# Layer 1 of a two-layer GNN and mixture-of-experts kernel: residual added per expert tile, result scattered to the output

### Which function is being tuned?

```python
def _L1_ffn_ref(x, gate_w, w1, w2, w3, sw1, sw2):
    xf = x.reshape(-1, D)
    logits = xf @ gate_w.T
    wts, idx = jax.lax.top_k(logits, K)          # K = 1, E = 8, D = 512, I = 256
    wts = jax.nn.softmax(wts, axis=-1)
    comb = jnp.einsum('nke,nk->ne', jax.nn.one_hot(idx, E, dtype=xf.dtype), wts)
    h = jax.nn.silu(jnp.einsum('nd,eid->nei', xf, w1)) * jnp.einsum('nd,eid->nei', xf, w3)
    y = jnp.einsum('nei,edi->nd', h * comb[:, :, None], w2)
    y = y + jax.nn.gelu(xf @ sw1.T, approximate=False) @ sw2.T
    return y.reshape(x.shape)
...
    x = x + _L1_ffn_ref(_layernorm(x, axis=-1)[None], ...)[0]
    return x
```

### Which lines change?

`sorted_out` and the gather behind the tile loop are gone. `xres` (after the shared network's sum) and the token numbers are scattered by GpSimd into the sorted order, to `sorted_res` and `sorted_tok`. For each tile SyncE loads the sorted residual rows and the 128 token numbers, VectorE adds the residual to the tile's result in `ob`, two iterations behind the products, and GpSimd scatters the 128 sums to the output by token number; rows that hold no token have the number 1024 and are dropped. All 15 tiles of `sorted_res` are zeroed at the start, where 7 of `sorted_out` were. Declarations of semaphores are left out here.

```diff
-ZEROED = 16 * (2 + T1 + T1 - TS)
+ZEROED = 16 * (2 + T1 + T1)
...
-    sorted_out = nc.dram_tensor("sorted_out", [T1 * P, D], F32, kind="Internal").ap()
+    sorted_res = nc.dram_tensor("sorted_res", [T1 * P, D], F32, kind="Internal").ap()
+    sorted_tok = nc.dram_tensor("sorted_tok", [T1 * P, 1], U32, kind="Internal").ap()
...
+        tok_i = sb("tok_i", [P, NT], U32)
+        tok_1 = sb("tok_1", [P, T1], U32)
...
-            for t in range(TS, T1):
-                sp.dma_start(sorted_out[t * P:(t + 1) * P, :], zeros[:, 0:D]).then_inc(zeroed, 16)
+            for t in range(T1):
+                sp.dma_start(sorted_res[t * P:(t + 1) * P, :], zeros[:, 0:D]).then_inc(zeroed, 16)
+            sp.wait_ge(tok_far, 1)
+            sp.dma_start(sorted_tok.rearrange("(p t) o -> p (t o)", t=T1), tok_1[:]).then_inc(tok_filled, 16)
...
                 sp.dma_start(xg[t % 2][:, 0:D], sorted_in[t * P:(t + 1) * P, :]).then_inc(x1_ready[t % 2], 16)
 
-            for t in range(T1):
-                if_used(sp, used, t, lambda: tile_rows(t))
+            def residual(t):
+                return xg[2 + t % 2][:, 0:D]
+
+            def tile_residual(t):
+                if t >= 2:
+                    sp.wait_ge(res_added, t - 1)
+                sp.dma_start(residual(t), sorted_res[t * P:(t + 1) * P, :]).then_inc(res_ready[t % 2], 16)
+                sp.dma_start(tok_1[:, t:t + 1], sorted_tok[t * P:(t + 1) * P, :]).then_inc(res_ready[t % 2], 16)
+
+            for t in range(T1 + 2):
+                if t < T1:
+                    if_used(sp, used, t, lambda: tile_rows(t))
 
                 for later in ((2, 3) if t == 1 else (t + 1,) if 3 <= t < T1 - 1 else ()):
                     if_used(sp, used, later, lambda: tile_weights(later))
-
-            for i in range(NT):
-                sp.wait_ge(out_ready, i + 1)
-                sp.dma_start(out[i * P:(i + 1) * P, :], xres[:, i, :]).then_inc(out_done, 16)
-            sp.wait_ge(out_done, 16 * NT)
+                if t == 2:
+                    sp.wait_ge(scattered_tok, 16 * NT)
+                    sp.wait_ge(scattered_res, 16 * NT)
+                if t >= 2:
+                    if_used(sp, used, t - 2, lambda: tile_residual(t - 2))
...
+            pool.iota(tok_i[:], pattern=[[P, NT]], base=0, channel_multiplier=1)
+            pool.memset(tok_1[:], N).then_inc(tok_far, 1)
...
             for i in range(NT):
                 pool.indirect_dma_start(sorted_in, bass.IndirectOffsetOnAxis(d1i[:, i:i + 1], 0), xn[:, i, :], None,
                                         bounds_check=T1 * P - 1, oob_is_err=False).then_inc(scattered1, 16)
-            for u in range(2):
-                pool.wait_ge(y1_stored[u], 16 * ((T1 + 1 - u) // 2))
-            for i in range(NT):
-                j = NT * TOP + i
-                pool.wait_ge(gat_used, j - 7)
-                pool.indirect_dma_start(gathered(j), None, sorted_out, bass.IndirectOffsetOnAxis(d1i[:, i:i + 1], 0),
-                                        bounds_check=T1 * P - 1, oob_is_err=False).then_inc(gat_ready[j % 8], 16)
+            pool.wait_ge(tok_filled, 16)
+            for i in range(NT):
+                pool.indirect_dma_start(sorted_tok, bass.IndirectOffsetOnAxis(d1i[:, i:i + 1], 0), tok_i[:, i:i + 1], None,
+                                        bounds_check=T1 * P - 1, oob_is_err=False).then_inc(scattered_tok, 16)
+            for i in range(NT):
+                pool.wait_ge(s2_evac, i + 1)
+                pool.indirect_dma_start(sorted_res, bass.IndirectOffsetOnAxis(d1i[:, i:i + 1], 0), xres[:, i, :], None,
+                                        bounds_check=T1 * P - 1, oob_is_err=False).then_inc(scattered_res, 16)
+
+            def write_out(t):
+                u = t % OS
+                pool.wait_ge(res_added, t + 1)
+                pool.indirect_dma_start(out, bass.IndirectOffsetOnAxis(tok_1[:, t:t + 1], 0), ob[u][:, 0:D], None,
+                                        bounds_check=N - 1, oob_is_err=False).then_inc(out_written[u], 16)
+
+                pool.wait_ge(out_written[u], 16 * (t // OS + 1))
+
+            pool.wait_ge(t1_ready, 1)
+            used = tiles_used(pool)
+            for t in range(T1):
+                if_used(pool, used, t, lambda: write_out(t))
...
             def tile_out(t):
-                u, e = t % 2, E0 + t
-                sc.wait_ge(dn_done, e + 1)
-                if t >= 2:
-
-                    sc.wait_ge(y1_stored[u], 16 * (t // 2))
+                u = t % OS
+                sc.wait_ge(dn_done, E0 + t + 1)
+                if t >= OS:
+
+                    sc.wait_ge(out_written[u], 16 * (t // OS))
                 copy(ob[u][:, 0:D], ps[:, 6, :]).then_inc(y_copied, 1)
-                sc.wait_ge(y_copied, t + 1)
-                nc.scalar.dma_start(sorted_out[t * P:(t + 1) * P, :], ob[u][:, 0:D]).then_inc(y1_stored[u], 16)
...
-                if t >= TS:
-                    with sc.If(used < t + 1):
-
-                        sc.sem_inc(y1_stored[t % 2], 16)
...
+            def add_residual(t):
+                rows_ = ob[t % OS][:, 0:D]
+                ve.wait_ge(res_ready[t % 2], 32 * (t // 2 + 1))
+                ve.wait_ge(y_copied, t + 1)
+                v.tensor_tensor(rows_, rows_, xg[2 + t % 2][:, 0:D], ALU.add).then_inc(res_added, 1)
+
             ve.wait_ge(t1_ready, 1)
             used = tiles_used(ve)
             xt_evacuate(0, E0, None)
             xt_evacuate(1, E0 + 1, None)
             multiply(0, E0, None)
-            for t in range(T1):
+            for t in range(T1 + 2):
                 if t < T1 - 1:
                     if_used(ve, used, t + 1, lambda: multiply((t + 1) % 2, E0 + t + 1, None))
                 if t < T1 - 2:
                     if_used(ve, used, t + 2, lambda: xt_evacuate(t % 2, E0 + t + 2, None))
-            ve.wait_ge(s2_evac, NT)
-            for i in range(NT):
-                j = NT * TOP + i
-                ve.wait_ge(gat_ready[j % 8], 16 * (j // 8 + 1))
-                v.tensor_tensor(xres[:, i, :], xres[:, i, :], gathered(j), ALU.add).then_inc(out_ready, 1)
-                ve.wait_ge(out_ready, i + 1)
-                v.tensor_copy(red[:, 5, 0:1], red[:, 0, 0:1]).then_inc(gat_used, 1)
+                if t >= 2:
+                    if_used(ve, used, t - 2, lambda: add_residual(t - 2))
```

More of the change, by code:

```diff
@@ L231, in build @@
         o_stored = [sem(f"o_stored{u}") for u in range(OS)]
+        res_ready, res_added = [sem(f"res_ready{u}") for u in range(2)], sem("res_added")
+        scattered_tok, scattered_res, tok_far, tok_filled = [
+            sem(n) for n in ("scattered_tok", "scattered_res", "tok_far", "tok_filled")]
+        out_written = [sem(f"out_written{u}") for u in range(OS)]
         gat_ready = [sem(f"gat_ready{u}") for u in range(8)]
@@ L238, in build @@
         scattered1, x1_ready = sem("scattered1"), [sem(f"x1_ready{u}") for u in range(2)]
-        y1_stored = [sem(f"y1_stored{u}") for u in range(2)]
-        out_ready, out_done = sem("out_ready"), sem("out_done")
         rows = lambda t: t.rearrange("(i p) d -> p i d", p=P)
```

### What does the profiler show before the change?

The page is one execution under the profiler, slowest core; times in us unless marked ns, Lnnn a source line. Parts: engine busy times, 40 slices in busy tenths (PEclk is TensorE's granted clock), DMA queues, the critical chain, the costliest instruction groups (busy, mean ns, idle before and its releaser), DMA issues.

```text
span 1072.9 us, 16408 instructions
## 1 busy us (share of the span) xinstructions
PE 930.7 (87%) x4692; PEld 610.1 (57%) x4693; DVE 424.7 (40%) x943; ACT 203.2 (19%) x393; POOL 206.0 (19%) x267
## 2 busy tenths in 40 slices
PE   4977789999899989799999999899963889999991
PEld 2422258778644465476776677577641336847780
DVE  5887652556782122221122211211214884422112
ACT  2387652001200001111111111111110111211110
POOL 1000000000067301111112211211216870020003
PEclk9988886999999989899999999999995999999996
DMA  8999940001334428898779998997875550057975
GB/s 326 396 386 386 385 168 1 1 30 49 158 145 186 147 83 289 299 371 278 258 249 334 384 343 275 368 351 302 307 266 161 162 154 1 1 195 271 341 270 177
DMA packets 74322, 248.20 MB, mean 231 GB/s; under 512 B 13071, under 2 KB 13711, under 8 KB 64416
## 3 DMA queue, kind: packets, MB, share of 16 engines
q1 hardware_dynamic: 53584, 200.08, 51.3%
q0 software_dynamic: 18816, 44.05, 12.2%
q10 hardware_dynamic: 1872, 3.41, 0.8%
HBM read 164.94 MB, written 83.36 MB: 231 GB/s over the span
## 4 chain that ended last, share of the span: by engine, by line
PE 74%; DVE 10%; DMA 8%; issue 6%; ACT 1%; POOL 1%; DVEq 0%; POOLq 0%; SPq 0%; ACTq 0%
PE ps L1186 60%; PE ps L1232 5%; PE ps L1365 4%; DMA zone<-sorted_in 3%; DMA ring<-in_we 2%; DVE xnT L873 2%; PE ps L1268 2%; DVE xres L1101 2%; PE ps L1367 1%; PE ps L1197 1%; DMA zone<-slot_out,gki 1%; DMA xres<-in_x 1%; DVE stats L767 1%; DVE mT L895 0%; DMA slot_out<-xnT 0%
## 5 line engine op out<-in xcount | busy, mean ns | idle before, releaser
L1186 PE MATMUL ps<-zone 128*128 128x128 f32 (+4 forms) x1200 | 219.9, 370 | 28.0 <-DVE zone L793 14.7
L1186 PEld LDWEIGHTS ps<-zone 128*128 128x128 f32 (+1 forms) x1200 | 147.0, 176 | 86.4 <-issue 73.3
L517 POOL DMA_DIRECT2D slot_out<-xnT x128 | 73.7, 576 | 365.8 <-ACT xnT L576 358.5
L1028 DVE TENSOR_TENSOR zone<-zone,ps 128x256 f32<-128x256 f32 (+1 forms) x49 | 23.0, 470 | 219.1 <-ACT zone L664 219.1
L1186 PE MATMUL ps<-ring,zone 128*64 128x256 f32 (+1 forms) x568 | 104.5, 433 | 4.3 <-issue 3.0
L510 POOL DMA_INDIRECT slot_in<-xn,dki x48 | 47.6, 992 | 310.0 <-issue 309.7
L1186 PE MATMUL ps<-zone,ring 128*128 128x128 f32 (+1 forms) x704 | 97.8, 297 | 3.1 <-DMA ring<-in_we 2.0
L1186 PEld LDWEIGHTS ps<-zone,ring 128*128 128x128 f32 x704 | 94.4, 191 | 7.0 <-issue 6.6
L1017 DVE COPY zone<-ps 128x512 f32<-128x512 f32 (+1 forms) x77 | 58.0, 753 | 90.8 <-PE ps L1365 51.7
L576 ACT ACTIVATE xnT<-ps 128x512 f32<-128x512 f32 (+1 forms) x109 | 59.2, 543 | 178.6 <-PE ps L1186 119.9
L1232 PE MATMUL ps<-xnT,zone 128*128 128x512 bf16 x270 | 73.3, 423 | 21.0 <-issue 11.8
(11 more groups left out here) (224 smaller groups left out, 951.0 us busy)
## 6 DMA issues: line engine op xcount, KB each, us to landing
ring<-in_we SPq DMA_DIRECT2D x39, 1536.0 KB, 8.6
zone<-in_we SPq DMA_DIRECT2D x32, 1536.0 KB, 9.5
slot_in<-zone SPq DMA_DIRECT2D x1, 24576.0 KB, 68.0
slot_out<-zone SPq DMA_DIRECT2D x1, 16384.0 KB, 110.6
zone<-slot_in SPq DMA_DIRECT2D x36, 256.0 KB, 7.5
spare<-in_we SPq DMA_DIRECT2D x6, 1536.0 KB, 9.3
slot_out<-xnT POOLq DMA_DIRECT2D x54, 128.0 KB, 7.2
zone<-slot_in SPq DMA_DIRECT2D x46, 128.0 KB, 7.4
```

What stands on the lines that cost most here:

```text
L517: pool.dma_start(rows_, src).then_inc(o_stored[u], 16)
L1028: v.tensor_tensor(act[:, u, :, 0:n], sil[:, u, :].rearrange("p (f n) -> p f n", f=KF)[:, :, 0:n], ps[:, 2 * u + 1, 0:KF * CAP].rearrange(" ...
L1186: return t_.matmul(o, l, r, start=start, stop=stop)
```

### How fast was the old version?

| what | us |
|---|---|
| median of 3 executions (lowest to highest) | 1074.06 (1067.83 to 1075.36) |
| the profiled execution's own time | 1074.55 |
| its span in the trace | 1072.9 |
| PE busy | 930.7 (87%) |
| DVE busy | 424.7 (40%) |
| POOL busy | 206.0 (19%) |
| ACT busy | 203.2 (19%) |

### Faster or slower?

New time over old: 1.0226, so slower.

| | before | changed |
|---|---|---|
| median, us (lowest to highest, 4 executions each) | 1070.94 (1065.93 to 1075.36) | 1095.66 (1095.06 to 1097.76) |
| ratio to before, 95% interval | | 1.0226, 1.0179 to 1.0272 |
| profiled execution: span, us | 1072.9 | 1096.1 |
| POOL busy, us | 206.0 | 225.3 |
| bytes moved by the DMA, MB | 248.20 | 250.32 |

The change costs 24.7 us. Executions of one program differ by more than one per cent (the kernel before took 1065.57 to 1082.54 us, median 1075.67, in 25 executions beside the first experiments). Medians and ranges are of all executions, while a ratio leaves out the slow ones, those over 1.5% above the fastest of the same kernel, and so it is not the quotient of the medians beside it.

What follows compares the result with a forecast made beforehand. Loop bound by TensorE, in places by late rows. Tail removed; scatters in at 985.5, nine tiles at 7.3 us to 1051, last multiply's product at 1063, four writes of 24 us: span 1087, time 1089 us, range 1068 to 1115.

Steps and rivals of the forecast that it cites:

- The tail that goes: Behind layer 1's tile loop: gather, add and store, some 20 us, are removed by the change.
- The scatters ahead of the loop: Before SyncE passes its third tile: 16 more GpSimd scatters, 1.28 us each, in at about 985.5, some 2 us late.
- The loop: Layer 1's tiles: rows wait behind VectorE's add, about 7.3 us a tile, 4 for landing and 3 for the rest.
- The end: Behind the last multiply: GpSimd writes one tile at a time, four writes, 24 us, to a span of about 1087.
- What it was set against: Not slower, 1066 us: shortest landings, loop at TensorE's step, two short writes; chances 0.07 faster by over 1%, 0.30 within 1%.

Runs made afterwards that it cites:

- the first experiments: Changed kernel with four residual buffers (1.0087), residual's scatter not waited for (1.0181), writes in flight (1.0094); kernel before with GpSimd also waiting for the output's stores (1.0009).
- a second trace without them: The kernel before, with GpSimd at its end also waiting for the output's stores: 1080.08 us, ratio 1.0009 (0.9955 to 1.0063).

### Why the prediction came out slower, and near the size

The forecast was 1089 us, slower, and the kernel takes 1095.66 us (ratio 1.0226, 1.0179 to 1.0272). The main cause: in the loop SyncE's queue waits, before each tile's rows, for an add that VectorE does only after it has evacuated the newest tile, while ahead of the loop GpSimd's 16 new scatters delay the first tile; and the tail that was to be removed is replaced by one as long. From GpSimd's first scatter of sorted rows to the end the traces show 125.0 us before and 144.1 changed: 8.1 us more to the first tile's multiply, 11.8 more in the loop, 0.7 less behind it.

- **The tail that goes.** The prediction took off some 20 us for gather, add and store. They did go, but the stretch from the last multiply to the end went only from 25.2 to 24.5 us.
- **The scatters ahead of the loop: the step that failed.** The prediction put the end of the 16 scatters at about 985.5, some 2 us behind the next load of rows, and left the first tile's rows as they were. It took for their landing the 7 us in which the last row scatter of the kernel before had been seen; the residual's scatters landed in 13.3 us in the median. Why, no run shows: the row scatters of the kernel before landed in 8.4, and they too had two weight loads of 1.5 MB beside them. It compared with the load of the fifth tile's rows, while the wait stands ahead of the fourth's, which had been issued at about 973. And it did not see that the scatters hold back the first tile. SyncE saw the sorted rows 10.9 us after the last of their scatters in place of 6.9 (3.9 us more). The first tile's load then landed in 8.1 us in place of 2.7, and its transposes began 8.1 us after the load was issued in place of 6.2 (1.9 more). TensorE, idle for 7.3 us where it had been idle for about 1.5, came back at a granted clock of 0.50 (from 982 to 986 us; 1.00 at the same point before), and from the transposes to the multiply it took 8.5 us in place of 6.2 (2.3 more). With the scatters alone put into the kernel before, the first multiply came 36.9 us after the first scatter in place of 29.3 and the kernel took 1.0108 times as long (1.0033 to 1.0182). All six traces of kernels with these scatters have 36.7 to 37.4 us here; a second trace without them has 31.0. The wait for them that the prediction priced was worth little: with SyncE not waiting, the whole stretch was 142.6 us, 1.5 less, because the fifth tile's weights waited for the late first tile's down product anyway (12.2 us).
- **The loop.** The prediction saw that rows can't run ahead of the add any more and gave 7.3 us a tile from a landing of 4 and 3 us for the rest. Measured: 7.27 us a tile over the last seven steps from load to load (1009.83 to 1060.75), a median landing of 4.4. With four residual buffers, so that the add waited for is two tiles older, the loop fell from 82.3 to 73.9 us and the kernel to 1.0087 times the one before (1.0055 to 1.0118). The loop's rise is thus mostly this wait. Of the 3.4 us that stay, 2.1 stay also when, besides the four buffers, GpSimd does not wait for its writes to land (72.6 us); that is little more than the 1.8 us by which two traces of the unchanged loop differ (70.5 and 68.7), and no run ties it to the added loads or writes.
- **The end: the right sum of wrong terms.** The prediction put four writes of 6 us, 24 us, behind the last multiply, and 24.5 were measured. The four writes took 14.9 us (1073.51 to 1088.4), 3.3 to 5.2 from one to the next, and the drain that ends GpSimd's program, which the prediction did not know of, 7.5. Without the wait for each landing the tail fell to 16.7 us and the kernel to 1.0094 times the one before (1.0056 to 1.0133).
- **What it was set against.** The way in which it could have ended not slower was a loop at TensorE's step, by loads and scatters that land near their shortest, and two short writes behind it. The loop and the tail nearly came about, but by another way: with four residual buffers and without the wait for each write, 72.6 us for the loop, 14.9 behind it, and a time level with the kernel before (0.9986, 0.9939 to 1.0034). The rows' loads landed in 8.0 us there, against 4.4 in the changed kernel with its longer loop, so that short landings were not what it took. The late first tile uses up most of the shorter tail.

The forecast's nearness to the result owes something to luck: the delay ahead of the loop, 8.1 us to the first multiply, was priced as 2 us of waiting, and the drain filled the place of writes priced too high. Counted from the first scatter, the prediction had the first rows behind the wait issued at 37.6 us, and the kernel issued them at 43.5; from these rows to the last ones it forecast 65.5 us, and they took 65.3.

In the profile all of GpSimd's transfers stand in a single software queue (q0). The eight token scatters stand in it right behind the row scatters, whose landing was then seen 3.9 us later. The Trainium skill's page DMA: Bandwidth & Descriptors, in its section SWDGE vs HWDGE vs iDMA, says that GpSimd's transfers have one software queue. The trace agrees with it.

The last three writes to the output, which found the DMA nearly idle, landed in 2.3, 2.7 and 2.2 us, where the median over all 13 was 4.1. The Trainium skill's page DMA: Bandwidth & Descriptors, in its section Anatomy of one DMA — SWDGE (gpsimd) path, gives a transfer from GpSimd a fixed cost of some 2.0 us, most of it the receipt of the write. The trace agrees with it for these writes.

### What carries over to other kernels?

A load that runs ahead stops running ahead as soon as a wait for late work stands before it in the same queue: read, for each new wait in a queue, which older issue it now holds back, and give the buffer behind it enough copies that the wait is for something long done. Before work is moved into an idle engine's time, look at what that engine's queue must deliver next: here 16 early scatters on GpSimd cost 6 to 8 us at the first tile, though GpSimd had nothing else to do. And an engine that ends the program brings its own end with it: leave the last transfers to one whose drain is short (here 7.5 us on GpSimd behind its last write, 0.013 on SyncE).

### What was not expected of the hardware?

- The drain at the end of GpSimd's program took 5.8 us after it had issued nothing for 7.4 us, and 7.5 us behind its last transfer in the changed kernel and in two of the experiments; SyncE's took 0.013 us, VectorE's 0.2 to 0.3.
- Eight scatters of 128 rows of 2 KB landed in 13.3 us in the median, with eight token scatters ahead of them in the queue and the first tiles' rows and two weight loads of 1.5 MB beside them. The eight row scatters of the kernel before, also with two such weight loads beside them, landed in 8.4, and the single scatters of the changed kernel to the output in 4.1.
- The granted clock of TensorE was 0.50, 1.2 GHz, from 982 to 986 us, behind an idle time of 7.3 us that ended at 980.90, and 1.00, 2.4 GHz, at the same work in the kernel before, behind an idle time of about 1.5 us.
